# Layer norms in one ScalarE operation each, aggregated statistics, and running places added on TensorE

### Which function is being tuned?

```python
def _layernorm(x, axis=-1, eps=1e-05):
    m = jnp.mean(x, axis=axis, keepdims=True)
    v = jnp.var(x, axis=axis, keepdims=True)
    return (x - m) / jnp.sqrt(v + eps)

# cross-attention, 16 heads of 8, rotary, causal
q = rotary(q @ Wq.T + bq, MAX_POS)
k = rotary(k @ Wk.T + bk, MAX_POS)
v = v @ Wv.T + bv
...
out = jnp.einsum('bhqk,bhkd->bhqd', jax.nn.softmax(scores, axis=-1), vh)
...
# feed-forward, 8 experts, 2 for each token, chosen by two features
h = jnp.mod(x_flat[:, :TOP_K].sum(axis=1).astype(jnp.int32), E)
sel = jnp.stack([h, jnp.mod(h + 1, E)], axis=1)
...
y = jnp.maximum(x_flat @ W1e + b1e, 0.0) @ W2e + b2e
return (acc + w[:, None] * y, None)
...
x = x + _L0_xattn_ref(_layernorm(x, axis=-1), ctx_1024, ctx_1024, ...)
x = x + _L0_ffn_ref(_layernorm(x, axis=-1), ...)
```

### What was edited?

Both layer norms now take mean and variance from `bn_aggr` on DVE (four operations in place of seven). POOL makes of them the scale and the shift, in four operations in place of one. ACT applies both in one operation for each tile in place of two. The first norm's four operations move from behind the exponentials of rounds 1 and 3 to the front of that of round 3; the second norm's are split in two. The copy of the maxima is now made in the odd round, behind the exponential. The running places are added to the ranks on PE, by a product with the identity, and the token numbers come from a table that POOL copies. Part of the routing moves from round 1 to round 2.

```diff
+            def scale_and_shift(m, b, op, before):
+                nc.gpsimd.tensor_scalar(b[:, 0, :], m[:, :, 1], EPS, None, ALU.add).then_inc(op, 1)
+                nc.gpsimd.tensor_scalar(b[:, 1, :], m[:, :, 0], -1.0, None, ALU.mult).then_inc(op, 1)
+                pool.wait_ge(op, before + 2)
+                nc.gpsimd.tensor_tensor(b[:, 2, :], b[:, 0, :], half[:], ALU.pow).then_inc(op, 1)
+                pool.wait_ge(op, before + 3)
+                return nc.gpsimd.tensor_tensor(b[:, 3, :], b[:, 1, :], b[:, 2, :], ALU.mult)
...
             def rstd(g):
-                pool.wait_ge(var_ready, 2 * (g + 1))
-                nc.gpsimd.tensor_tensor(lnb[:, 6, :], lnb[:, 5, :], lnb[:, 7, :], ALU.pow).then_inc(rstd_ready, 1)
+                pool.wait_ge(var_ready, GB * (g + 1))
+                if g >= 1:
+                    pool.wait_ge(xn_ready, GB * g)
+                scale_and_shift(mv, lnb, rstd_op, 3 * g).then_inc(rstd_ready, 1)
...
             def scatter(g, t):
                 pool.wait_ge(rowi_ready, g + 1)
+                if t == 0:
+                    nc.gpsimd.tensor_copy(xr[g % 3][:, :, 2 * D].bitcast(I32), tok[:, g * GB:(g + 1) * GB]).then_inc(tok_in_row, 1)
+                    pool.wait_ge(tok_in_row, g + 1)
...
-            def x_mean(g):
+            def norm_x(g):
                 act.wait_ge(rstd_ready, g + 1)
                 for t in range(GB):
-                    nc.scalar.activation(xn[g % 2][:, t, :], xin[g % 3][:, t, :], ACT.Identity,
-                                         bias=lnb[:, 0, t:t + 1]).then_inc(x_mean_off, 1)
-            def x_scale(g):
-                act.wait_ge(x_mean_off, GB * g)
-                for t in range(GB):
-                    nc.scalar.activation(xn[g % 2][:, t, :], xn[g % 2][:, t, :], ACT.Copy,
-                                         scale=lnb[:, 6, t:t + 1]).then_inc(xn_ready, 1)
+                    nc.scalar.activation(xn[g % 2][:, t, :], xin[g % 3][:, t, :], ACT.Identity, bias=lnb[:, 3, t:t + 1],
+                                         scale=lnb[:, 2, t:t + 1]).then_inc(xn_ready, 1)
...
                 if t == 0:
-                    if batch(n + 1):
-                        evac_maxima(n + 1)
                     if batch(n - 2):
                         evac_o(n - 2)
                     if batch(n - 3):
                         evac_attnT(n - 3)
+                if h == 3 and group(g + 2, 1):
+                    norm_x(g + 2)
+                if h == 0 and group(g - 2):
+                    norm_route(g - 2, (2, 3))
                 if 0 <= r < PAIRS:
                     exp(r)
-                if h == 1 and group(g + 2, 1):
-                    x_mean(g + 2)
-                if h == 3 and group(g + 2, 1):
-                    x_scale(g + 2)
+                if t == 1 and batch(n + 2):
+                    evac_maxima(n + 2)
                 if h == 7 and group(g - 1):
-                    route_mean(g - 1)
-                if h == 0 and group(g - 2):
-                    route_scale(g - 2)
+                    norm_route(g - 1, (0, 1))
...
                 o = ps_a[:, 0:(GB + 1) * E_N].rearrange("p (t e) -> p t e", e=E_N)
-                mm(o[:, 0:GB, :], tri[:], oh[g % 2][:], start=True, stop=False, skip_group_check=True)
+                if g >= 1:
+                    pe.wait_ge(place_read, g)
+                mm(o[:], ident[:], place[1 - g % 2][:].rearrange("p (t e) -> p t e", t=1).to_broadcast((P, GB + 1, E_N)),
+                   start=True, stop=False, skip_group_check=True)
+                mm(o[:, 0:GB, :], tri[:], oh[g % 2][:], start=False, stop=False, skip_group_check=True)
...
+            def aggregate(b, st, op, before, var_done):
+                dve.wait_ge(op, before + GB)
+                for t in range(GB):
+                    nc.vector.bn_aggr(b[:, t, :], st[:, t, :]).then_inc(var_done, 1)
...
             def route_place(g):
                 dve.wait_ge(rank_ready, g + 1)
-                tt(at[:], o[:, 0:GB, :], old[:].rearrange("p (b e) -> p b e", b=1).to_broadcast((P, GB, E_N)),
-                   ALU.add).then_inc(place_op, 1)
-                tt(place[g % 2][:], o[:, GB, :], old[:], ALU.add).then_inc(place_read, 1)
-                ts(tok[g % 2][:], tok[1 - g % 2][:], float(GT), None, ALU.add).then_inc(place_op, 1)
-                dve.wait_ge(place_op, base + 2)
-                tt(at2[:], at[:], oh[g % 2][:], ALU.mult).then_inc(place_op, 1)
-                nc.vector.tensor_copy(xr[g % 3][:, :, 2 * D].bitcast(I32), tok[g % 2][:]).then_inc(place_op, 1)
+                tt(at2[:], o[:, 0:GB, :], oh[g % 2][:], ALU.mult).then_inc(place_op, 1)
+                nc.vector.tensor_copy(place[g % 2][:], o[:, GB, :]).then_inc(place_read, 1)
```

More of the change, by code:

```diff
@@ L63, in build @@
         masks = sb("masks", [P, 4, P], BF16)
-        cols = sb("cols", [P, GB + XW])
+        cols = sb("cols", [P, NG * GB + XW])
         row_consts = sb("row_consts", [P, 2 * D + sum(ROW_CONSTS)])
@@ L88, in build @@
         stats = sb("stats", [P, GB, 6])
-        lnb = sb("lnb", [P, 8, GB])
+        mv = sb("mv", [P, GB, 2])
+        lnb = sb("lnb", [P, 4, GB])
         stats2 = sb("stats2", [P, GB, 6])
-        ln2b = sb("ln2b", [P, 8, GB])
+        mv2 = sb("mv2", [P, GB, 2])
+        ln2b = sb("ln2b", [P, 4, GB])
+        half = sb("half", [P, GB])
         gate = sb("gate", [P, RING])
@@ L96, in build @@
         tri, ones, maskq, maskk = (masks[:, i, :] for i in range(4))
-        tok_first = cols[:, 0:GB]
-        pad = cols[:, GB:GB + XW]
+        tok = cols[:, 0:NG * GB].bitcast(I32)
+        pad = cols[:, NG * GB:NG * GB + XW]
         bvr, bor = row_consts[:, 0:D], row_consts[:, D:2 * D]
@@ L111, in build @@
         place = [sb(f"place{i}", [P, E_N]) for i in range(2)]
-        at = sb("at", [P, GB, E_N])
         at2 = sb("at2", [P, GB, E_N])
         rowi = [sb(f"rowi{i}", [P, GB], I32) for i in range(2)]
-        tok = [sb("tok0", [P, GB]), tok_first]
         padi = sb("padi", [P, E_N], I32)
@@ L165, in build @@
         xn_ready = sem("xn_ready")
-        x_mean_off = sem("x_mean_off")
-        x2_mean_off = sem("x2_mean_off")
+        rstd_op = sem("rstd_op")
+        rstd2_op = sem("rstd2_op")
         ctxT_ready = sem("ctxT_ready")
@@ L206, in build @@
         place_op = sem("place_op")
+        tok_in_row = sem("tok_in_row")
         rowi_ready = sem("rowi_ready")
@@ L381, in _ @@
         def _(pool):
-            nc.gpsimd.memset(lnb[:, 7, :], -0.5).then_inc(set_by_pool, 1)
+            nc.gpsimd.memset(half[:], -0.5).then_inc(set_by_pool, 1)
             nc.gpsimd.memset(kblk[1][:], 0.0).then_inc(set_by_pool, 1)
@@ L389, in _ @@
                 nc.gpsimd.memset(vaug[i][:, :, :, DH:VW], 1.0).then_inc(set_by_pool, 1)
+            def scale_and_shift(m, b, op, before):
[5 more added lines that the diff above has]
+                return nc.gpsimd.tensor_tensor(b[:, 3, :], b[:, 1, :], b[:, 2, :], ALU.mult)
             def rstd(g):
-                pool.wait_ge(var_ready, 2 * (g + 1))
-                nc.gpsimd.tensor_tensor(lnb[:, 6, :], lnb[:, 5, :], lnb[:, 7, :], ALU.pow).then_inc(rstd_ready, 1)
+                pool.wait_ge(var_ready, GB * (g + 1))
+                if g >= 1:
+                    pool.wait_ge(xn_ready, GB * g)
+                scale_and_shift(mv, lnb, rstd_op, 3 * g).then_inc(rstd_ready, 1)
             def rstd2(g):
-                pool.wait_ge(var2_ready, 2 * (g + 1))
-                nc.gpsimd.tensor_tensor(ln2b[:, 6, :], ln2b[:, 5, :], lnb[:, 7, :], ALU.pow).then_inc(rstd2_ready, 1)
+                pool.wait_ge(var2_ready, GB * (g + 1))
+                if g >= 1:
+                    pool.wait_ge(xn2_ready, GB * g)
+                scale_and_shift(mv2, ln2b, rstd2_op, 3 * g).then_inc(rstd2_ready, 1)
             def add_bo(g):
@@ L461, in pass_gate @@
             def pass_gate(j):
-                return nc.gpsimd.tensor_tensor(gate[:, j:j + 1], lnb[:, 7, 0:1], lnb[:, 7, 0:1], ALU.add)
+                return nc.gpsimd.tensor_tensor(gate[:, j:j + 1], half[:, 0:1], half[:, 0:1], ALU.add)
             def store(j, r):
@@ L497, in evac_xT, with norm_route @@
                 nc.scalar.activation(xT[:], bank(g, "xT"), ACT.Copy).then_inc(xT_in_sb, 1)
-            def x_mean(g):
+            def norm_x(g):
                 act.wait_ge(rstd_ready, g + 1)
                 for t in range(GB):
-                    nc.scalar.activation(xn[g % 2][:, t, :], xin[g % 3][:, t, :], ACT.Identity,
-                                         bias=lnb[:, 0, t:t + 1]).then_inc(x_mean_off, 1)
-            def x_scale(g):
-                act.wait_ge(x_mean_off, GB * g)
-                for t in range(GB):
-                    nc.scalar.activation(xn[g % 2][:, t, :], xn[g % 2][:, t, :], ACT.Copy,
-                                         scale=lnb[:, 6, t:t + 1]).then_inc(xn_ready, 1)
-            def route_mean(g):
```

(57 more changed lines are left out.)

### What did one profiled run look like?

The page is one execution under the profiler, slowest core; times in us unless marked ns, Lnnn a source line. Parts: engine busy times, 40 slices in busy tenths (PEclk is TensorE's granted clock), DMA queues, the critical chain, the costliest instruction groups (busy, mean ns, idle before and its releaser), DMA issues.

```text
span 455.2 us, 10661 instructions
## 1 busy us (share of the span) xinstructions
PE 371.9 (82%) x3503; PEld 253.5 (56%) x3504; DVE 298.4 (66%) x798; ACT 185.4 (41%) x492; POOL 212.5 (47%) x225
## 2 busy tenths in 40 slices
PE   4696998969879879798887951059999999999992
PEld 1432443534434334244433421059999999999992
DVE  6586576978788788677774523726666666566651
ACT  1134446475544553554445432023333333344430
POOL 7334445447746566457373544303433334334432
PEclk9999799999999899889898975569999999999998
DMA  8142411324123203001010001621121111111100
GB/s 210 48 128 51 140 38 66 96 72 129 43 91 95 95 13 106 25 28 47 26 38 12 18 33 47 139 70 28 52 69 52 52 49 52 48 41 50 55 28 0
DMA packets 30486, 28.21 MB, mean 62 GB/s; under 512 B 5985, under 2 KB 25318, under 8 KB 30448
## 3 DMA queue, kind: packets, MB, share of 16 engines
q1 hardware_dynamic: 26512, 20.04, 14.9%
q0 software_dynamic: 2784, 6.32, 4.2%
q10 hardware_dynamic: 1152, 1.37, 1.5%
HBM read 15.76 MB, written 7.95 MB: 52 GB/s over the span
## 4 chain that ended last, share of the span: by engine, by line
PE 62%; POOL 11%; DVE 8%; issue 7%; ACT 7%; DMA 3%; SPq 0%; POOLq 0%; ACTq 0%; DVEq 0%
PE ps_s L675 11%; PE ps_s L827 8%; PE ps_tt L838 7%; PE ps_t L827 7%; PE ps_o L838 7%; PE ps_o L721 5%; POOL ex L427 4%; POOL rows L433 4%; PE ps_a L644 3%; DVE nmax L984 3%; ACT ex L532 3%; PE ps_s L681 2%; POOL ln2b L397 2%; PE ps_tt L740 2%; DMA xin<-in_x 2%
## 5 line engine op out<-in xcount | busy, mean ns | idle before, releaser
L427 POOL TENSOR_SCALAR_AFFINE_SELECT ex<-ex 128x1024 f32<-128x1024 f32 x64 | 69.9, 1092 | 92.6 <-ACT ex L532 92.6
L532 ACT ACTIVATE ex<-ps_t 128x1024 f32<-128x1024 f32 x64 | 65.2, 1018 | 80.9 <-PE ps_t L704 80.9
L984 DVE TENSOR_REDUCE nmax<-ps_s 128x8 f32<-128x1024 f32 x62 | 75.5, 1217 | 21.5 <-PE ps_s L681 21.4
L675 PE MATMUL ps_s<-kblk,natq 32*128 32x512 f32 x248 | 76.6, 696 | 7.7 <-DVE nmax L984 7.7
L694 PE MATMUL ps_t<-qblk,natk 32*128 32x512 f32 x256 | 78.9, 694 | 0.5 <-ACT ex L532 0.3
L721 PEld LDWEIGHTS ps_o<-ex,vaug 128*32 128x32 f32 x1024 | 25.4, 113 | 70.4 <-issue 39.4
L721 PE MATMUL ps_o<-ex,vaug 128*32 128x128 f32 x1024 | 43.5, 290 | 25.5 <-ACT oT L540 15.6
L470 POOL DMA_INDIRECT out<-qblk x39 | 49.6, 1272 | 20.8 <-POOL gate L463 13.3
L1116 DVE COPY ex<-w 128x1032 f32 x39 | 27.4, 703 | 28.4 <-issue 28.2
L463 POOL TENSOR_TENSOR gate<-lnb 128x1 f32<-128x1 f32 x39 | 7.1, 183 | 79.4 <-DVE qblk L1134 79.3
L433 POOL DMA_INDIRECT rows<-xr,rowi x32 | 32.0, 1001 | 20.7 <-DVE rowi L951 14.1
(11 more groups left out here) (141 smaller groups left out, 636.6 us busy)
## 6 DMA issues: line engine op xcount, KB each, us to landing
qblk<-rows SPq DMA_DIRECT2D x39, 128.5 KB, 2.1
w<-in_L_ffn_W SPq DMA_DIRECT2D x8, 512.0 KB
ctxb<-in_ctx SPq DMA_DIRECT2D x8, 256.0 KB, 3.3
xin<-in_x SPq DMA_DIRECT2D x8, 256.0 KB, 3.4
kblk<-natk SPq DMA_DIRECT2D x32, 64.0 KB, 2.3
qblk<-natq SPq DMA_DIRECT2D x32, 64.0 KB, 2.1
nmr<-nmt SPq DMA_DIRECT2D x64, 4.0 KB
rows<-cols SPq DMA_DIRECT2D x5, 128.5 KB, 4.1
```

Of the source, the lines that this page charges most:

```text
L427: nc.gpsimd.affine_select(out=e, in_=e, pattern=[[0, 2 * HQ], [1, L]], compare_op=ALU.is_ge, fill=0.0, base=0, channel_multiplier=-1).then ...
L532: nc.scalar.activation(ex[:, r % EXB], ps_t[:].rearrange("p b (h l) -> p (b h) l", h=HQ), ACT.Exp, scale=SCALE).then_inc(exp_done, 1)
L675: mm(heads(s_bank(p), j), natq[g % 2][q, tok], kblk[g % 2][q, :, tok], start=True, stop=False, skip_group_check=True)
L984: nc.vector.tensor_reduce(nmax[m % 2][:, half * 2 * HQ:(half + 1) * 2 * HQ], bank[:].rearrange("p b (h l) -> p (b h) l", h=HQ), AX.X, ALU. ...
```

### What were the times without the change?

| | before |
|---|---|
| time, median of 3 (lowest, highest) | 455.5 us (452.41, 457.09) |
| the profiled execution: its time, its span | 456.94 us, 455.2 us |
| PE, DVE, ACT, POOL busy, share of the span | 82%, 66%, 41%, 47% |
| PE busy from 90 to 130 us, granted clock | 33.68 us of 40, 0.96 |
| one layer norm pass over a 128x128 tile on ACT (L503, L510) | 389 ns each |
| a `TENSOR_TENSOR` of 128x4 on DVE: line 868, line 869 | 144 to 154 ns, 1052 to 1060 ns |
| line 941 and line 946 on DVE, 128x32 | 172 ns, 1228 ns |
| first expert tile's load from DRAM begins | 299.40 us |

### What did the forecast say?

PE was taken to set the pace for only part of each attention group, with stalls elsewhere; 13 us over six groups plus 1 to 2 at the ends gave 14 to 15, kept as 12: 443.5 us, range 436 to 452.

### Did it help?

Run time went up by 0.74%.

The changed kernel took 459.12 us (median of 20 runs, 455.2 to 463.71) against 455.5 us before: the ratio is 1.0074, with a 95% interval of 1.0041 to 1.0106. The kernel became slower by about 0.7%. Four of the 20 runs, 462.08 to 463.71 us, count as slow ones and are left out of the ratio, which goes by the means of the others.

What follows compares the result with a forecast made beforehand.

Steps and rivals of the forecast that it cites:

- the prediction's sum of 14 to 15: Whole kernel: 13 us from about six attention groups plus 1 to 2 us at start and last routing; 12 kept.
- the change removes both: Attention rounds 1 to 3: ACT's delay and DVE's place arithmetic go; up to 3.2 us a group free, 2.2 counted.
- DVE or the exponential's loop as the next limit: Whole kernel: either may take over as the limit, so 12 us kept from the sum of 14 to 15.
- The move of the first norm: Attention: first norm goes to round 3, maxima copied ahead of it; part of the 2.2 us a group counted.
- give that back: Rounds 7 to 0: three more POOL operations add 0.6 to 0.8 us; two fewer ACT passes, maxima's copy gone, offset it.
- The strongest way to be slower: Round 7: longer POOL chain behind mask and scatters, norms delaying exponentials, 1.5 us a group more: 464 us; over 1% slower 0.06.
- Start and end: Start and last routing: together save 1 to 2 us, for four ACT passes less in each.

### Why was the prediction wrong?

The forecast was 443.5 us, with 436 to 452 as the range; measured were 459.12 us, slower by a ratio of 1.0074 (1.0041 to 1.0106). A time within 1% of the kernel before had been given a chance of 0.13.

**The main cause.** The change moves the one-hot of the classes, which TensorE needs for its rank products in round 2 of a group, from DVE's list in round 1 to behind the maxima of round 2, and TensorE then stands for it: 8.9 us between 60 and 260 us, where the change had taken 9.9 us of waits for ScalarE's copy `oT` out of the same round. With the one-hot alone put back in round 1 the changed kernel took 445.95 us, 13.2 us less; with the one-hot alone moved to round 2, the old kernel took 465.65 us, against 455.75.

Where the time went shows in one traced execution of each kernel, between the starts of ScalarE's exponentials, with the 64 rounds counted from 0. In rounds 0 to 15 nothing is routed yet.

| kernel | 0 to 15 | 15 to 59 | 59 to 63 |
|---|---|---|---|
| before | 51.28 us | 164.50 | 9.94 |
| changed | 44.21 | 170.72 | 9.94 |
| changed, one-hot back in round 1 | 44.21 | 157.49 | 9.95 |
| the same, and two of GpSimd's four operations on VectorE | 44.21 | 153.76 | 9.94 |
| before, one-hot late | 49.90 | 167.77 | 16.12 |

The change gained 7.1 us while there was no routing, and lost 6.2 us as soon as there was. With the one-hot back it gained 7.0 us in the middle column too, 14.1 us in all, the size of the prediction's sum of 14 to 15. In part that is luck: what the prediction counted on gives more, 17.8 us in all with the POOL series shortened too, and the longer series, which the sum set at nothing, takes 3.7 us of it in these traces.

**The step "the change removes both", which freed two rounds down to TensorE's pace.** This step failed. What it says of ACT and of the place arithmetic is right: both left the chain of waits. But the sum took the rounds as free afterwards, and never asked what DVE does in round 2 now. It kept back some 2 us for DVE or the exponential's loop as the next limit. The diff shows the move of the one-hot, and the prediction gives it no term; it cost 13.2 us. From the exponential of a group's round 1 to the transpose in its round 3 the kernel before took 9.30 us (127.08 to 136.38), the changed one 10.4 (121.73 to 132.16), and with the one-hot back in round 1 it took 7.55 (117.66 to 125.21). So without the one-hot the gain is 1.75 us in this group, where 2.2 were forecast; the two groups without routing gained 7.1 us together.

**The move of the first norm.** The mechanism was right: taking ACT's passes over the first norm out of round 1 frees the copy `oT`. With the one-hot in round 1, putting these passes back behind the exponential of round 1 brought the wait for `oT` in round 2 back (16.8 us in five) and cost 30 us, 475.9 against 445.95. That is more than the move is worth in the old kernel: the wait is 3.4 us each time, against 2.0 there. The longer POOL series that ACT stands for is the likely reason, but no run shortened it there.

The change also moves half of the first norm's statistics on DVE out of round 2 (they were taken in rounds 2 and 4 and are now in rounds 4 and 6). All the variants of the changed kernel keep that, so its share in the gain is not shown.

**The step "give that back", which set the longer POOL series at the end of a group off against two ACT passes less.** This step failed too. The extra was estimated at 0.18 us for each of three operations, 0.6 to 0.8 in all. They took 0.23, 0.24 and 0.21 us, and with the gaps between them the series went from 1.01 to 1.96 us. ACT, from its start on the norm to the end of its share of `oT` in the chain, went from 122.58 - 120.87 = 1.71 to 117.04 - 115.89 = 1.15 us. That leaves 0.95 - 0.56 = 0.4 us a group; TensorE's wait for `oT` at the start of a group grew by more, from 10.5 to 17.0 us in six groups, 1.1 each. With two of the four operations (epsilon and the negation) computed on DVE the wait fell to 12.3 us and the time by 6.2 us, to 452.9 (448.69 to 457.43). With the one-hot back in round 1 as well the kernel took 437.94 us, 8.0 us less than with the one-hot alone back, ratio 0.9626 (0.9572 to 0.968). That is 17.8 us under the old kernel beside it (455.75): the idea of the change pays, and two details of its placing cost 21.2 us.

**The strongest way to be slower.** The prediction named the longer POOL series in round 7, with norms in front of the exponentials and nothing gained in rounds 1 to 3, as the way to a slower kernel, at 464 us; slower by over 1% had a chance of 6%. The series did cost; the larger part was the one-hot, not the norms in front of the exponentials. TensorE stood for an exponential only 0.6 us between 60 and 260 us (0.3 before).

**Start and end.** The 1 to 2 us forecast for the two ends are not there. The first exponential starts at 37.12 us against 37.03, and from the last one to the load of the first expert tile it is 37.33 us (261.99 to 299.32) against 36.65 (262.75 to 299.40).

**What stays open.** The traced executions of old and new are equal in time, so they do not show where the last 3.6 us between the medians lie. Of the changed kernel's 20 runs, the ten with a mean granted clock of 0.908 to 0.918 took 455.2 to 459.8 us, and the ten with 0.881 to 0.899 took 459.1 to 463.7. Two variants that also have the one-hot in round 2 were traced with about half the clock in their last four rounds: these took 16.81 us in the changed kernel with two POOL operations moved to DVE (clock 0.50) and 16.12 in the old kernel with the one-hot late (0.54), against 9.94 in the two traces that are compared here (1.00). Such a stretch would account for runs about 6 us longer. But no execution of the changed kernel that had it was traced, and no run changed the clock alone, so it isn't shown. Why the clock falls behind one wait for the one-hot and not behind another stays open as well.

### What carries over to other kernels?

When a diff takes a wait out of a round, go through every engine's list in that round as it will stand afterwards, and price what was moved in as well as what was moved out: for each moved result, ask who reads it first and in which round. In a kernel of fixed lists, a producer belongs ahead of the long operation that precedes its reader, even if its engine has spare time: DVE was only 61% busy when the one-hot cost 13 us. Compare traces by stage, and not only at the end: here a gain of 7.1 us and a loss of 6.2 us stood behind two equal times. And four small operations that wait for each other, in front of an engine that holds up TensorE, should be counted with their gaps, and those that need not be there computed earlier on an engine with room.

### What did the runs show of the hardware?

**Small operations on POOL** of 128x4 elements took longer than the 183 ns of the 128x1 addition (line 463 before the change) from which the prediction took its price: 237 and 225 ns for `TENSOR_SCALAR`, 198 to 200 for the product, 1044 for the power, and 0.07 to 0.09 us between two that depend on each other. On DVE, four `BATCH_NORM_AGGREGATE` with no wait between them took 0.36 us together, though each is listed with 154 ns.

**The same product of 128x32 elements on DVE** took 1.22 to 1.23 us in four groups and 0.19 us in the other four with both inputs in SBUF, and 190 to 193 ns each time when one of them came from PSUM:

```profile
L946 DVE TENSOR_TENSOR at<-at,oh x8: 191/706/1229, 103.5 to 286.1; 128x32 f32<-128x32 f32 x8
```

```profile
L938 DVE TENSOR_TENSOR at<-ps_a,oh x8: 190/192/193, 97.8 to 286.1; 128x32 f32<-128x32 f32 x8
```

The first is the kernel before, the second the one after; the three numbers are the least, the median and the largest duration, and the 706 is only the middle between two clusters. The long ones lie beside an addition of 128x512 on GpSimd, and end with it:

```profile
134.21 1.27 POOL L406 TENSOR_TENSOR xb<-xin,row_consts 128x512 f32<-128x512 f32 x1
134.30 1.23 DVE L946 TENSOR_TENSOR at<-at,oh 128x32 f32<-128x32 f32 x1
```

The Trainium skill, in "GPSIMD Engine Reference", section "1. Specifications", says that GpSimd shares its SBUF interfaces with VectorE and that they contend when a VectorE instruction has two SBUF inputs. These lines agree with it, and so does the addition that VectorE does just before (line 941), which has one input in PSUM: it took 0.17 us at 133.71, in the middle of a mask on GpSimd (133.15 to 134.24).

It also bears on the one-hot: its comparison has two SBUF inputs. Behind the maxima of round 2, in four of the eight groups, it starts 0.4 us into a mask and takes 0.89 us, until 0.2 us after the mask's end:

```profile
125.89 1.09 POOL L444 TENSOR_SCALAR_AFFINE_SELECT ex<-ex 128x1024 f32<-128x1024 f32 x1
...
126.30 0.89 DVE L925 TENSOR_TENSOR rt<-rt,row_consts 128x192 f32<-128x192 f32 x1
```

With the one-hot back in round 1 it took 0.36 us in seven of eight groups. The loser can also be the mask: once, in the changed kernel, the comparison started 0.12 us behind it (220.91 us) and took only 0.34 us, while the mask took 1.42 us and not 1.09.
